# Expert tiles of two 128-slot halves, each half with its own expert, and the first layer's bias carried by a constant feature

## The chip, the core and the metric

The program runs on one core of a Trainium2 chip. TensorE (PE) does the matmuls, VectorE (DVE) and ScalarE (ACT) the elementwise work, GpSimd (POOL) sends rows by indirect DMAs, and SyncE (SP) issues nearly all other DMAs. Each engine has a sequencer that reads its own instruction stream in order, handles register and semaphore instructions itself, and passes the rest on to the engine. The metric is the time of one execution in microseconds (us), less is better.

## The reference

`x` is 4 sequences of 1024 tokens with 128 features. Three stages follow one another; each adds to `x`:

```python
x = x + 0.5 * ffn(layernorm(x))     # mixture of experts
x = x + lru(layernorm(x))           # linear recurrence along the sequence
x = x + 0.5 * ffn(layernorm(x))     # the same experts again

def ffn(x):                         # 8 experts, hidden size 512
    logits = x @ router_w.T + router_b
    topk_val, topk_idx = top_k(logits, 2)
    weights = softmax(topk_val)
    # for each of a token's two experts:
    h1, h2 = split(x @ w1[e].T + b1[e], 2)      # 2 * 512 columns
    y = (silu(h1) * h2) @ w2[e].T + b2[e]
    return sum of weight * y over the two experts
```

`layernorm` has no scale and no offset, so the 128 features of a normalised token sum to zero.

## The kernel before

A mixture stage (`f` is 0 or 1) first sorts: for each sequence `g` it normalises, computes logits on PE, picks two experts on DVE, ranks each token within its expert and computes a slot number; POOL then sends each token's row to its slot in a DRAM buffer (`rows`), once per chosen expert. An expert's slots lie together. A row holds 128 features as an fp16 high part and an fp16 low part, a destination and a weight. `tile_table` on DVE then lists, for each tile, the first row (`toff_i`) and the expert (`tex_i`). A tile is 256 slots of one expert, so each expert may end with a tile that is partly padding, and `NTILE` is 8192 / 256 + 7 = 39, for any routing.

Then comes the tile loop, with all five engines working on it and semaphores between them. For tile `t`:

- SP (`load`) reads the first row and the expert from the tables into registers, transposes the tile's rows from DRAM into `xt_t` (one of 4 buffers), loads destinations and weights (`meta`) and the expert's first bias (`bias`). In tiles 4 to 11 it also writes padding rows of one expert (`pad`).
- PE loads the expert's number from `tex_i` into a register. `up` then makes the 8 column blocks of the first layer (4 of the gate, 4 of the value, in 4 PSUM banks); each block is three matmuls with 256 moving columns (weight high part times data high part, times data low part, and weight low part times data high part). Each weight block's address is made from the expert's register. `down` of the tile before follows: for each of its two halves of 128 slots one matmul adds the second bias and 12 multiply the activations (stationary) by the second layer's weights (moving, 128 columns).
- ACT (`gates`) applies SiLU to a gate block with the bias as a per-partition operand; DVE (`activate`) adds the value's bias and multiplies; ACT (`act_high`) casts two blocks to fp16 and DVE (`act_low`) makes the low part; ACT (`weighted`) multiplies the finished `down` by the tokens' weights.
- POOL (`take_meta`, `send_y`) sends the result rows to their tokens by two indirect DMAs, and in the first tiles also the rest of the last sequence's rows.

The tiles are written out one by one where a table or a count needs it (`peel`) and otherwise in a hardware loop of 4 tiles per step (`expert_tiles`). During the tiles of `f` = 0 DVE also works on tables for the recurrence. `up` for tile `t` stands ahead of `down` for `t` - 1 on PE. The first layer's weights come from DRAM expert by expert into `wst` (two buffers); ACT scales and casts the high part (`weight_high`), DVE makes the low part (`weight_low`), and SP may refill the buffer.

Of the kernel before, what the change touches and what calls it, by code (L numbers as in the profile page):

```python
# [6 lines left out]
FP16 = mybir.dt.float16  # L7
I32 = mybir.dt.int32
# [10 lines left out]
SLOT = 256  # L19
NTILE = TOPK * TOK // SLOT + NE - 1  # L20
# [12 lines left out]
PEEL = 6  # L33
ROW_PEEL, LOAD_PEEL = 14, 18
AHEAD = 6
SEGS = BATCH * NE
WHOLE = [(TOPK * SEQ * (g + 1) - NE * (SLOT - 1) + SLOT - 1) // SLOT for g in range(BATCH - 1)]
FIRST_OF = [0] + WHOLE
# [8 lines left out]
def macaron_block(nc, x, nu_log, theta_log, b_re, b_im, c_re_t, c_im_t, d_vec, gamma_log,  # L47
                  router_t, router_b, w1_t, b1_t, w2_t, b2, out):
    ctx = ExitStack()
    with ctx:  # L50
# [6 lines left out]

        rows_dram = [nc.dram_tensor(f"rows{f}", [NE * REG + SLOT, ROWW], FP32, kind="Internal").ap() for f in range(2)]
        y_dram = [nc.dram_tensor(f"y{f}", [TOPK * TOK, P], FP32, kind="Internal").ap() for f in range(2)]
# [22 lines left out]
        bias = sb("bias", [P, STEP, 2 * HB])  # L82
# [3 lines left out]

        rev_i = sb("rev_i", [P, 2 * NE + NTILE], I32)
        rev_f = sb("rev_f", [P, 2 * NE + NTILE])
# [27 lines left out]
        reached = sb("reached", [P, NTILE, SEGS + 1])  # L116
        at_tile = sb("at_tile", [P, NTILE])
        tile_row = sb("tile_row", [P, NTILE])
        entry_i = sb("entry_i", [P, NTILE], I32)
# [3 lines left out]
        toff_i = sb("toff_i", [P, 2, NTILE], I32)  # L123
        tex_i = sb("tex_i", [P, 2, NTILE], I32)
        pad_i = sb("pad_i", [P, 2, NE], I32)
        padrow = sb("padrow", [P, 2, ROWW])
# [4 lines left out]
        xt_t = sb("xt_t", [P, STEP, 2, SLOT], FP16)  # L131
        gate = sb("gate", [P, HB, SLOT])
        act = sb("act", [P, HB, SLOT])
# [32 lines left out]
        acth = sb("acth", [P, BUFS, HB, SLOT], FP16)  # L166
        actl = sb("actl", [P, BUFS, HB, SLOT], FP16)
# [5 lines left out]
        logit_ps, rank_ps = bank[2], bank[3]  # L173

# [9 lines left out]
        s_b1u = sem("s_b1u")  # L184
# [22 lines left out]
        s_bias = [sem(f"s_bias{i}") for i in range(STEP)]  # L207
# [48 lines left out]
        def expert_tiles(eng, f, tile, peel=PEEL):  # L256

            def peeled(t):
                tile(t, t, lambda u: f * NTILE + t + u, lambda u, each: each * sent_before(f, t + u))

            steps = max(0, (NTILE - 1 - peel) // STEP)
            for t in range(peel):
                peeled(t)
            if steps == 0:
                return
            with eng.Fori(1, 1 + steps) as h:
                made = {}  # L270

                def value(step, const):
                    if (step, const) not in made:
                        made[step, const] = eng.snap(h * step + const)
                    return made[step, const]

                for t in range(peel, peel + STEP):
                    tile(t, value(STEP, t - STEP), lambda u: value(STEP, f * NTILE + t + u - STEP),
                         lambda u, each: value(each, each * (sent_before(f, t + u) - 1)))
            for t in range(peel + steps * STEP, NTILE):  # L280
                peeled(t)
# [5 lines left out]
        def _(sp):  # L287
# [12 lines left out]
            for e in range(NE):  # L300
                if e >= 2:

                    sp.wait_ge(s_wl, 2 * (e - 1))
                sp.dma_start(wst[:, e % 2, 0:2 * HID], w1_t[:, e, :]).then_inc(s_w[e % 2], 16)
                sp.dma_start(wst[:, e % 2, 2 * HID:], w2_t[:, e, :]).then_inc(s_w[e % 2], 16)

            for f in range(2):
# [3 lines left out]
                def pad(e):  # L311
                    row0 = sp.value_load(pad_i[0:1, f, e:e + 1], min_val=0, max_val=NE * REG - SLOT)
                    sp.dma_start(rows_dram[f][bass.ds(row0, SLOT), :].rearrange("(p r) w -> p r w", r=2),
                                 padrow[:, :, :]).then_inc(s_pad, 16)

                def load(t, s, n, dma):
                    row0 = sp.value_load(toff_i[0:1, f, bass.ds(s, 1)], min_val=0, max_val=NE * REG)
# [3 lines left out]
                    if t == FIRST_OF[BATCH - 1]:  # L321
# [3 lines left out]
                    wait(sp, s_up[HB - 1], n(1 - STEP))  # L325
                    sp.dma_start_transpose(xt_t[:, t % STEP, :, :], halves_dram[f][bass.ds(row0, SLOT), 0:2 * P])\  # L326
                        .then_inc(s_xt[t % STEP], 16)

                    wait(sp, s_dest, n(1 - STEP))
                    sp.dma_start(meta[:, t % STEP, :, :],  # L330
                                 rows_dram[f][bass.ds(row0, SLOT), P:].rearrange("(r p) w -> p r w", p=P))\
                        .then_inc(s_meta[t % STEP], 16)
                    expert = sp.value_load(tex_i[0:1, f, bass.ds(s, 1)], min_val=0, max_val=NE - 1)

                    wait(sp, s_act[HB - 1], n(1 - STEP))
                    sp.dma_start(bias[:, t % STEP, :].unsqueeze(1), b1g[:, bass.ds(expert, 1), :])\  # L336
                        .then_inc(s_bias[t % STEP], 16)
                    if STEP <= t < STEP + NE:
                        pad(t - STEP)
                    if t == STEP + NE:  # L340
                        sp.dma_start(rows_dram[f][NE * REG:NE * REG + SLOT, :].rearrange("(p r) w -> p r w", r=2),
                                     padrow[:, :, :]).then_inc(s_pad, 16)
# [912 lines left out]
```

## Time and profile before

| what | value |
|---|---|
| time, median of 3 runs | 624.6 us (622.54 to 626.53) |
| the profiled execution: its own time, its span | 628.84 us, 627.0 us |
| PE matmul, PE weight load, busy share of the span | 74%, 65% |
| DVE, ACT, POOL, busy share | 72%, 56%, 53% |
| chain that ended last, by engine | DVE 32%, ACT 22%, issue 16%, POOL 10%, SPq 8%, PE 5%, DMA 5% |

The span is from the first to the last instruction of the program in that one execution. A busy share counts an engine's own instructions; register, branch and semaphore instructions of its sequencer are not in it. "issue" in the chain is time in which an engine waited for nothing that the profile shows, "SPq" the queue of SP. Matmuls overlap, so the time of PE between two of them is read from the difference of their starts, not from the duration of one.

### The profile page before, as it was taken

How to read it: one execution, taken by the hardware profiler on the slowest of the kernel's cores; microseconds unless marked ns; L12 is line 12 of the kernel's file. 1: busy time of each engine (PE TensorE's matmuls, PEld its weight loads, DVE VectorE, ACT ScalarE, POOL GpSimd, SP SyncE). 2: the span in 40 equal slices, each digit the busy share in tenths (PEclk: the TensorE clock that was granted, in tenths of full speed). 3: DMA queues.
4: the chain of work that ended last, by engine and by line, in shares of the span. 5: the costliest groups of instructions: out<-in, count | busy, mean ns of one | idle time of the engine just before them, and what ended most of it. 6: DMA issues, size and time to landing. Idle time of an engine off the chain costs nothing.

```text
span 627.0 us, 16453 instructions
## 1 busy us (share of the span) xinstructions
PE 461.4 (74%) x4576; PEld 407.8 (65%) x4577; DVE 449.8 (72%) x1336; ACT 351.3 (56%) x798; POOL 334.5 (53%) x463
## 2 busy tenths in 40 slices
PE   2543038999999999983688894409889999999910
PEld 1433027888887788773587884308778988989910
DVE  6897966777777877763969989456665777777725
ACT  4658335676666666662506642317766777777710
POOL 1277777876544455551000377774875556556630
PEclk9999999999999999996687898559999999999955
DMA  6143533433222222205200011123443333223128
GB/s 198 70 148 103 162 97 86 100 96 86 60 62 60 41 50 50 45 14 168 101 2 0 14 52 47 57 60 62 96 100 86 64 65 64 53 52 66 33 94 307
DMA packets 94524, 49.71 MB, mean 79 GB/s; under 512 B 81902, under 2 KB 84720, under 8 KB 94484
## 3 DMA queue, kind: packets, MB, share of 16 engines
q1 hardware_dynamic: 85396, 32.31, 20.9%
q0 software_dynamic: 9088, 16.94, 8.6%
q8 instruction: 16, 0.26, 0.2%
q14 instruction: 24, 0.20, 0.1%
HBM read 17.25 MB, written 23.24 MB: 65 GB/s over the span
## 4 chain that ended last, share of the span: by engine, by line
DVE 32%; ACT 22%; issue 16%; POOL 10%; SPq 8%; PE 5%; DMA 5%; ACTq 1%; DVEq 0%; POOLq 0%
DVE act L959 11%; POOL rows L393 9%; ACT acth L529 8%; ACT gate L521 7%; ACT yout L539 5%; DVE actl L965 4%; DMA yin<-y 3%; DVE bn L630 2%; SPq L326 2%; DVE xres L885 2%; PE bank L1125 2%; ACT xn L452 1%; PE bank L1039 1%; SPq L330 1%; SPq L336 1%
## 5 line engine op out<-in xcount | busy, mean ns | idle before, releaser
L414 POOL DMA_INDIRECT y<-yout,dest x156 | 165.0, 1057 | 139.8 <-ACT yout L539 109.9
L393 POOL DMA_INDIRECT rows<-rows,slot_i x128 | 137.4, 1073 | 129.6 <-DVE slot_i L708 91.2
L1147 PE MATMUL bank<-xt_t,w1h 128*128 128x256 f16 x624 | 172.5, 276 | 36.4 <-DMA xt_t<-rows 30.5
L1148 PE MATMUL bank<-xt_t,w1h 128*128 128x256 f16 x624 | 172.2, 276 | 0.0
L1149 PE MATMUL bank<-xt_t,w1l 128*128 128x256 f16 x624 | 172.0, 276 | 0.0
L965 DVE TENSOR_TENSOR actl<-act,acth 128x512 f16<-128x512 f32 x156 | 108.7, 697 | 75.8 <-ACT acth L529 75.7
L959 DVE SCALAR_TENSOR_TENSOR act<-bank,bias,gate 128x256 f32<-128x256 f32 x312 | 138.3, 479 | 31.4 <-ACT gate L521 30.2
L529 ACT CAST acth<-act 128x512 f16<-128x512 f32 x156 | 96.4, 618 | 100.5 <-DVE act L959 88.1
L521 ACT ACTIVATE gate<-bank,bias 128x256 f32<-128x256 f32 x312 | 131.3, 477 | 27.7 <-PE bank L1149 22.6
L1164 PE MATMUL bank<-w2h,acth 128*128 x624 | 123.3, 224 | 0.0
L1166 PE MATMUL bank<-w2h,actl 128*128 x624 | 122.6, 221 | 0.0
L1165 PE MATMUL bank<-w2l,acth 128*128 x624 | 122.4, 220 | 0.0
L1147 PEld LDWEIGHTS bank<-xt_t,w1h 128*128 x624 | 61.5, 99 | 49.2 <-issue 41.0
L452 ACT ACTIVATE xn<-xres,shift,rstd 128x128 f32<-128x128 f32 x96 | 38.2, 481 | 61.5 <-DVE shift L653 61.5
L1029 PE MATMUL bank<-ident,xn 128*128 128x128 f32 x96 | 22.4, 382 | 61.5 <-ACT xn L452 61.5
L1149 PEld LDWEIGHTS bank<-xt_t,w1l 128*128 x624 | 61.7, 99 | 8.0
L1148 PEld LDWEIGHTS bank<-xt_t,w1h 128*128 x624 | 61.7, 99 | 6.7
L1164 PEld LDWEIGHTS bank<-w2h,acth 128*128 128x128 f16 x624 | 60.9, 98 | 5.6
L1165 PEld LDWEIGHTS bank<-w2l,acth 128*128 128x128 f16 x624 | 61.0, 98 | 0.7
L1166 PEld LDWEIGHTS bank<-w2h,actl 128*128 128x128 f16 x624 | 61.1, 98 | 0.0
L1029 PEld LDWEIGHTS bank<-ident,xn 128*128 128x128 f32 x96 | 15.3, 194 | 65.6 <-ACT xn L452 54.5
L539 ACT ACTIVATE yout<-bank,weight 128x128 f32<-128x128 f32 x156 | 48.3, 359 | 9.8 <-PE bank L1166 6.7
(199 smaller groups left out, 558.5 us busy)
## 6 DMA issues: line engine op xcount, KB each, us to landing
yin<-y SPq DMA_DIRECT2D x16, 512.0 KB, 4.5
wst<-in_w_t SPq DMA_DIRECT2D x8, 512.0 KB, 3.7
y<-yout,dest POOLq DMA_INDIRECT x156
rows<-padrow SPq DMA_DIRECT2D x18, 130.0 KB
xres<-in_x SPq DMA_DIRECT2D x8, 256.0 KB, 4.4
wst<-in_w_t SPq DMA_DIRECT2D x8, 256.0 KB, 4.1
rows<-rows,slot_i POOLq DMA_INDIRECT x128, 2.3
out<-xres SPq DMA_DIRECT2D x4, 512.0 KB, 6.4
```

The costliest lines, as they stand in the source:

```text
L393: pool.indirect_dma_start(out=rows_dram[f], out_offset=bass.IndirectOffsetOnAxis(ap=slot_i[:, k, f, g, t:t + 1], axis=0), in_=rows[:, k, g ...
L414: pool.indirect_dma_start(out=y_dram[f], out_offset=bass.IndirectOffsetOnAxis(ap=dest[:, t % STEP, r:r + 1], axis=0), in_=yout[:, t % STEP ...
L521: nc.scalar.activation(gate[:, j, :], up_ps[j][:, 0:SLOT], ACT.Silu, scale=1.0 / WS, bias=bias[:, t % STEP, j:j + 1]).then_inc(s_gate[j], 1)
L529: nc.scalar.copy(acth[:, t % BUFS, 2 * half:2 * half + 2, :], act[:, 2 * half:2 * half + 2, :]).then_inc(s_acth[half], 1)
L959: V.scalar_tensor_tensor(act[:, j, :], up_ps[j][:, SLOT:], bias[:, t % STEP, HB + j:HB + j + 1], gate[:, j, :], ALU.add, ALU.mult).then_in ...
L965: V.tensor_tensor(actl[:, t % BUFS, h2, :], act[:, h2, :], acth[:, t % BUFS, h2, :], ALU.subtract).then_inc(s_actl[half], 1)
L1147: T.matmul(o, w1h[:, bass.ds(at, P)], xt_t[:, t % STEP, 0, :], start=True, stop=False)
L1148: T.matmul(o, w1h[:, bass.ds(at, P)], xt_t[:, t % STEP, 1, :], start=False, stop=False)
L1149: ins = T.matmul(o, w1l[:, bass.ds(at, P)], xt_t[:, t % STEP, 0, :], start=False, stop=True)
L1164: T.matmul(o, acth[:, t % BUFS, c, rs], w2h[:, bass.ds(at[c], P)], start=False, stop=False)
L1165: T.matmul(o, acth[:, t % BUFS, c, rs], w2l[:, bass.ds(at[c], P)], start=False, stop=False)
L1166: ins = T.matmul(o, actl[:, t % BUFS, c, rs], w2h[:, bass.ds(at[c], P)], start=False, stop=(c == HB - 1))
```

## The change

`SLOT` becomes 128, and a tile (`PAIR`, 256 slots) is two halves that each have a first row and an expert of their own. There are 64 + 8 = 72 halves, so 36 tiles. With that:

- `up` has a loop over the two halves inside each column block: 48 matmuls of 128 columns instead of 24 of 256, with weight addresses from the half's own expert register. In `down` each half uses its own expert's register too. PE loads two expert numbers per tile.
- SP reads two first rows and issues two transposes and two `meta` loads per tile. There is no `bias` load and no read of the expert on SP.
- The first bias goes into the product: the last feature of a row is replaced by the constant 1, and since features sum to zero its weights are subtracted from those of the other 127 features. PE makes these differences from `wst` with a constant matrix `dif_t`, two fp32 matmuls of 512 columns per expert (`weight_differences`); ACT and DVE read them from PSUM. The bias itself is put into the last row of `w1h` and `w1l` through DRAM. `gates` then has no bias operand and `activate` is a plain product.
- `tile_table` works with one half per partition instead of a grid of 39 x 33 values, and one matmul (`entry` by the identity) turns the list into a row.
- All tiles are written out on every engine; the hardware loops are gone.

On PE, one column block of `up` in the second tile (`act0` and `xt1` are the semaphores for a free bank and for landed rows). ISA and REGISTER_ALU are register instructions. Before:

```order
L1132 TENSOR_LOAD tex_i
L1147 ISA [waits s_act0,s_xt1]
L1147 MATMUL bank<-xt_t,w1h 128x256
L1148 MATMUL bank<-xt_t,w1h 128x256
L1149 REGISTER_ALU
L1149 MATMUL bank<-xt_t,w1l 128x256
```

Now, with the first half whole and the beginning of the second:

```order
L1150 TENSOR_LOAD tex_i x2
L1167 ISA [waits s_act0,s_xt1]
L1167 MATMUL bank<-xt_t,w1h 128x128
L1168 MATMUL bank<-xt_t,w1h 128x128
L1169 REGISTER_ALU
L1169 MATMUL bank<-xt_t,w1l 128x128
L1167 ISA
```

The two register instructions stood ahead of three matmuls of 256 columns, and now stand ahead of three of 128.

On PE, in `down`, the place where the first half of the slots ends and the second begins. Before:

```order
L1164 ISA
L1164 MATMUL bank<-w2h,acth 128x128
L1165 REGISTER_ALU
L1165 MATMUL bank<-w2l,acth 128x128
L1166 MATMUL bank<-w2h,actl 128x128
L1162 MATMUL bank<-b2p,ones 128x128
L1164 MATMUL bank<-w2h,acth 128x128
L1165 MATMUL bank<-w2l,acth 128x128
```

Now:

```order
L1185 ISA
L1185 MATMUL bank<-w2h,acth 128x128
L1186 REGISTER_ALU
L1186 MATMUL bank<-w2l,acth 128x128
L1187 MATMUL bank<-w2h,actl 128x128
L1182 ISA
L1182 MATMUL bank<-b2p,ones 128x128
L1185 ISA
L1185 MATMUL bank<-w2h,acth 128x128
L1186 REGISTER_ALU
L1186 MATMUL bank<-w2l,acth 128x128
```

Before, the second half used the addresses that the first had made; now it makes its own. Over the whole program PE's stream has 1872 ISA, 1728 REGISTER_ALU and 144 TENSOR_LOAD instructions, that is 26, 24 and 2 per tile.

On SP, the load of one tile that waits for a buffer (`up3`: the transposed rows of four tiles ago are used; `dest`: their destinations are taken). Before:

```order
L317 TENSOR_LOAD toff_i
L317 ISA x2
L326 ISA [waits s_up3]
L326 DMA_TRANSPOSE xt_t<-rows 128x2x256
L330 ISA [waits s_dest]
L330 DMA meta<-rows 128x2x2
L333 TENSOR_LOAD tex_i
L333 ISA x2
L336 ISA [waits s_act3]
L336 DMA bias<-b1g 128x8
```

Now:

```order
L321 TENSOR_LOAD toff_i
L321 ISA x2
L321 TENSOR_LOAD toff_i
L321 ISA x2
L326 ISA [waits s_up3]
L326 DMA_TRANSPOSE xt_t<-rows 128x2x128
L326 ISA
L326 DMA_TRANSPOSE xt_t<-rows 128x2x128
L331 ISA [waits s_dest]
L331 DMA meta<-rows 128x2
L331 ISA
L331 DMA meta<-rows 128x2
```

Four DMAs stand where three stood, and two table reads as before.

The core of the diff:

```diff
-SLOT = 256
-NTILE = TOPK * TOK // SLOT + NE - 1
+SLOT = 128
+PAIR = 2 * SLOT
+NHALF = TOPK * TOK // SLOT + NE
+NTILE = NHALF // 2
...
-        def expert_tiles(eng, f, tile, peel=PEEL):
...
+        def expert_tiles(f, tile):
+
+            for t in range(NTILE):
+                tile(t, f * NTILE + t)
...
+            sp.wait_ge(s_b1, 2)
+            for i in range(2):
+                sp.dma_start(b1_dram[i], b1hl[:, i, :]).then_inc(s_b1row, 16)
+            sp.wait_ge(s_b1row, 32)
+            for i, w1 in enumerate((w1h, w1l)):
+                sp.dma_start(w1[P - 1:P, :], b1_dram[i].rearrange("(o r) n -> o (r n)", o=1)).then_inc(s_b1put, 16)
...
+                    for r in range(2):
+                        sp.dma_start_transpose(xt_t[:, t % STEP, r, :, :], halves_dram[f][bass.ds(row0[r], SLOT), 0:2 * P])\
+                            .then_inc(s_xt[t % STEP], 16)
...
             def weight_high(e):
+                for c in range(2):
+                    at = e * 2 * HID + c * WCHUNK
+                    act_e.wait_ge(s_wd, 2 * e + c + 1)
+                    nc.scalar.mul(w1h[0:P - 1, at:at + WCHUNK], dif_ps[(2 * e + c) % 4][0:P - 1, :], WS)\
+                        .then_inc(s_wh, 1)
...
-                V.scalar_tensor_tensor(act[:, j, :], up_ps[j][:, SLOT:], bias[:, t % STEP, HB + j:HB + j + 1],
-                                       gate[:, j, :], ALU.add, ALU.mult).then_inc(s_act[j], 1)
+                V.tensor_tensor(act[:, j, :], up_ps[j][:, PAIR:], gate[:, j, :], ALU.mult).then_inc(s_act[j], 1)
...
+            def weight_differences(e):
+
+                pe.wait_ge(s_w[e % 2], 32 * (e // 2 + 1))
+                for c in range(2):
+                    i = 2 * e + c
+                    if i == 3:
+
+                        pe.wait_ge(s_b1, 2)
+                    if i >= 4:
+
+                        pe.wait_ge(s_wl, 3 * (e - 2) + c + 1)
+                    T.matmul(dif_ps[i % 4][0:P - 1, :], dif_t[:, 0:P - 1], wst[:, e % 2, c * WCHUNK:(c + 1) * WCHUNK],
+                             start=True, stop=True).then_inc(s_wd, 1)
...
                 rank(0, g)
+                if g == 0:
+                    pe.wait_ge(s_dif_t, 1)
+                for e in (2 * g, 2 * g + 1):
+                    weight_differences(e)
...
-                        o = up_ps[j][:, half * SLOT:(half + 1) * SLOT]
-                        T.matmul(o, w1h[:, bass.ds(at, P)], xt_t[:, t % STEP, 0, :], start=True, stop=False)
-                        T.matmul(o, w1h[:, bass.ds(at, P)], xt_t[:, t % STEP, 1, :], start=False, stop=False)
-                        ins = T.matmul(o, w1l[:, bass.ds(at, P)], xt_t[:, t % STEP, 0, :], start=False, stop=True)
+                        for r in range(2):
+                            o = up_ps[j][:, half * PAIR + r * SLOT:half * PAIR + (r + 1) * SLOT]
+                            w_h, w_l = [w[:, half * HID + j * P:][:, bass.ds(at[r], P)] for w in (w1h, w1l)]
+                            T.matmul(o, w_h, xt_t[:, t % STEP, r, 0, :], start=True, stop=False)
+                            T.matmul(o, w_h, xt_t[:, t % STEP, r, 1, :], start=False, stop=False)
+                            ins = T.matmul(o, w_l, xt_t[:, t % STEP, r, 0, :], start=False, stop=True)
...
+                    pe.wait_ge(s_wl, 3 * NE)
+                    pe.wait_ge(s_b1put, 16 * 2)
```

## Rows read from the trace of the kernel before

**Rows 1.** First and last matmuls of both tile stages, PE timeline: start, length, what.

```profile
87.90 0.39 PE L1147 MATMUL bank<-xt_t,w1h 128*128 128x256 f16 x1 [13.15 <-DMA xt_t<-rows]
...
283.30 0.31 PE L1166 MATMUL bank<-w2h,actl 128*128 x1
...
421.88 0.39 PE L1147 MATMUL bank<-xt_t,w1h 128*128 128x256 f16 x1 [11.67 <-DMA xt_t<-rows]
...
597.94 0.23 PE L1162 MATMUL bank<-b2p,ones 128*128 x1 [2.20 <-DVE actl L965]
...
600.49 0.31 PE L1166 MATMUL bank<-w2h,actl 128*128 x1
```

**Rows 2.** ACT timeline, one tile of the second stage.

```profile
502.61 0.62 ACT L539 ACTIVATE yout<-bank,weight 128x128 f32<-128x128 f32 x2
...
504.58 0.62 ACT L529 CAST acth<-act 128x512 f16<-128x512 f32 x1 [0.26 <-DVE act L959]
...
506.35 0.62 ACT L529 CAST acth<-act 128x512 f16<-128x512 f32 x1 [0.78 <-DVE act L959]
506.88 0.62 ACT L539 ACTIVATE yout<-bank,weight 128x128 f32<-128x128 f32 x2
```

**Rows 3.** PE timeline: the end of an `up`, a whole `down`, the next `up`.

```profile
520.79 0.27 PE L1149 MATMUL bank<-xt_t,w1l 128*128 128x256 f16 x1
520.90 0.22 PE L1162 MATMUL bank<-b2p,ones 128*128 x1
...
521.12 0.23 PE L1164 MATMUL bank<-w2h,acth 128*128 x1
...
521.36 0.23 PE L1164 MATMUL bank<-w2h,acth 128*128 x1
...
521.59 0.23 PE L1164 MATMUL bank<-w2h,acth 128*128 x1
...
521.82 0.22 PE L1162 MATMUL bank<-b2p,ones 128*128 x1
...
522.49 0.22 PE L1166 MATMUL bank<-w2h,actl 128*128 x1
522.97 0.28 PE L1147 MATMUL bank<-xt_t,w1h 128*128 128x256 f16 x1 [0.26 <-issue]
```

**Rows 4.** Line L1164: its matmuls and its register instructions, min/median/max ns.

```profile
L1164 PE MATMUL bank<-w2h,acth x624: 217/220/312, 95.9 to 600.3; 128*128 x156
L1164 PEldq FUSED_REGOPS  x312: 46/46/46, 95.8 to 598.7; - x156
```

**Rows 5.** Line L1132: reads of an expert's number by PE's sequencer, ns.

```profile
L1132 PEldq TENSOR_LOAD <-tex_i x98: 296/303/563, 87.1 to 594.8; - x98
```

**Rows 6.** Windows: busy time of PE, PEld, DVE, ACT, POOL, then PEclk.

```profile
100.00:104.00 4.00, 1.87 (x31) 1.67 (x29) 1.08 (x5) 1.72 (x5) 2.45 (x7) 1.00 0.32 69
...
428.00:597.00 169.00, 159.85 (x1882) 144.86 (x1879) 117.88 (x228) 123.84 (x304) 105.97 (x158) 1.00 0.31 66
```

**Rows 7.** SP's queue: transposes of tiles with padding, then of tiles without.

```profile
456.16 1.23 SPq L326 DMA_TRANSPOSE xt_t<-rows  x1
...
461.14 1.23 SPq L326 DMA_TRANSPOSE xt_t<-rows  x1
...
485.01 1.24 SPq L326 DMA_TRANSPOSE xt_t<-rows  x1
...
488.91 1.23 SPq L326 DMA_TRANSPOSE xt_t<-rows  x1
```

**Rows 8.** DVE timeline: the table's grid operations, second stage.

```profile
412.08 1.50 DVE L733 TENSOR_TENSOR reached<-rev_f,first 128x1287 f32<-128x1287 f32 x1
...
416.67 0.20 DVE L737 TENSOR_TENSOR at_tile<-at_tile,tile_row 128x39 f32<-128x39 f32 x1
```

**Rows 9.** PE timeline: four fp32 transposes of 128 columns during sorting.

```profile
33.46 1.12 PE L1029 MATMUL bank<-ident,xn 128*128 128x128 f32 x4 [7.18 <-ACT xn L452]
```

More of the change, by code:

```diff
@@ L323, in load @@
                         sp.wait_ge(s_pad, 16 * (NE + 1) * (f + 1))
[L325 to L337, printed above, removed]
+                    row0 = [sp.value_load(toff_i[0:1, f, 2 * t + r:2 * t + r + 1], min_val=0, max_val=NE * REG)
+                            for r in range(2)]
+                    wait(sp, s_up[HB - 1], n + 1 - STEP)
+                    for r in range(2):
+                        sp.dma_start_transpose(xt_t[:, t % STEP, r, :, :], halves_dram[f][bass.ds(row0[r], SLOT), 0:2 * P])\
+                            .then_inc(s_xt[t % STEP], 16)
+                    wait(sp, s_dest, n + 1 - STEP)
+                    for r in range(2):
+                        sp.dma_start(meta[:, t % STEP, r, :], rows_dram[f][bass.ds(row0[r], SLOT), P:])\
+                            .then_inc(s_meta[t % STEP], 16)
                     if STEP <= t < STEP + NE:
@@ L575, in _, with tile @@
                 act_e.wait_ge(s_tab, f + 1)
-                expert_tiles(act_e, f, tile)
-                t = NTILE - 1
-                weighted(t, lambda u: f * NTILE + t + u, lambda u, each: each * sent_before(f, t + u))
+                def tile(t, n):
+                    gates(t, 0, n)
+                    gates(t, 1, n)
+                    gates(t, 2, n)
+                    act_high(t, 0, n)
+                    gates(t, 3, n)
+                    act_high(t, 1, n)
+                    if t >= 1:
+                        weighted(f, t - 1, n - 1)
+                expert_tiles(f, tile)
+                weighted(f, NTILE - 1, f * NTILE + NTILE - 1)
         @block.vector
@@ L1129, in cx, with experts_of, up @@
                         ins.then_inc(s_cx, 1)
-            def expert_of(f, s):
-                return nc.values_load(tex_i[0:1, f, bass.ds(s, 1)], engines=[mybir.EngineType.PE], min_val=0,
-                                      max_val=NE - 1,
-                                      skip_runtime_bounds_check_because="VectorE made the table's experts: "
-                                      "0 .. NE, and at most NE - 1")
-            def up(e_reg, t, n, landed):
+            def experts_of(f, t):
+                return [nc.values_load(tex_i[0:1, f, 2 * t + r:2 * t + r + 1], engines=[mybir.EngineType.PE], min_val=0,
+                                       max_val=NE - 1,
+                                       skip_runtime_bounds_check_because="VectorE made the table's experts: "
+                                       "0 .. NE, and at most NE - 1") for r in range(2)]
+            def up(t, n, landed, experts):
+                at = [pe.snap(e * (2 * HID)) for e in experts]
                 pe.wait_ge(s_xt[t % STEP], landed)
```

251 lines of the change are left out of this document (114 added, 137 removed).

## The prediction

> **What bounds the kernel now.** I read the windows first, to find the stages, then the timelines of one tile on each engine, then the lines of PE's stream. The two tile stages hold most of the time. PE works on tiles from 87.90 to 283.30 us and from 421.88 to 600.49 us [rows 1], 195.4 and 178.6 us, which is 5.01 and 4.58 us for each of the 39 tiles. Outside of them stand the sorting, the recurrence and the final sums, which the change touches at a few places only.
>
> Inside a tile of the second stage ACT's rows show a relay: from one `yout` to the next 506.88 - 502.61 = 4.27 us pass, and twice in it ACT stands idle until DVE has finished `act`, 0.26 and 0.78 us [rows 2]. So ACT and DVE set the pace by handing blocks to each other. PE is close behind. In `up`, matmuls of 256 columns follow each other every 0.11 us (520.79 to 520.90), so 24 take 2.64 us; from the start of the following `down` to the next `up` 522.97 - 520.90 = 2.07 us pass [rows 3]. That makes 4.7 us in this tile, which has the loop's step in it, and less in the three others of a step.
>
> The rows that decide this case are in the middle of that `down`. Its two halves have the same 13 matmuls, but the first runs slower: its groups of three start at 521.12, 521.36, 521.59 and 521.82, so 0.235 us per group, while the 12 steps from 521.82 to 522.49 of the second half take 0.67 us, 0.056 us each or 0.167 us per group [rows 3]. What differs is the sequencer's work. Line L1164 has 624 matmuls and only 312 register instructions [rows 4]: the first half makes the weight addresses, with two register instructions per group, and the second uses them again. I read from this that PE's sequencer needs about 0.235 us for two such instructions (not the 46 ns that stand as the duration of one), and that the matmuls it passes on meanwhile cost it next to nothing. In `up` the same two instructions stand ahead of three matmuls of 256 columns, which keep the array busy for 0.33 us; there the sequencer runs ahead and nothing is seen of it.
>
> **The change part by part.** PE's stream. After the change every group of `up` is three matmuls of 128 columns, 0.167 us of array time by the second half of `down` [rows 3], behind the same two register instructions, 0.235 us. The array then waits for the sequencer in all groups: 16 in `up` and 8 in `down`, since the second half of `down` makes its own addresses too. I take 0.24 us, the slowest of the three differences in [rows 3], because nothing is left to even out a late one: `up` 16 x 0.24 = 3.84 us; `down` 2 x (0.12 for the bias matmul with its one register instruction + 4 x 0.24) = 2.16 us. The two reads of expert numbers come on top. One takes 0.303 us [rows 5], so two are at least 0.61 us; dearer than 1.15 us they hardly are, since that is what one read and the whole loop step take in the trace, from the last slow group at 521.82 to 522.97 [rows 3]. The loop step goes away, so I take 0.85 us, two reads with the gaps around them. Together 6.85 us, say 6.9 us per tile (lower bound 24 x 0.23 + 0.24 + 0.61 = 6.4, upper 24 x 0.25 + 0.24 + 1.15 = 7.4).
>
> On the price of such a read the Trainium skill, page "DMA: Bandwidth & Descriptors", section "Latency and other measured facts", says that a `tensor_load` has a floor of about 600 ns. The trace shows 303 ns at the median and 296 at the least [rows 5], so it does not agree here, and I keep the trace's value.
>
> What lies under 6.9 us. ACT and DVE need 4.27 us per tile by their relay [rows 2], and `gates` without a bias operand and `activate` as a plain product can only leave that or lower it; both fit into the cover, as do DVE's tables in the first stage, by which its tiles are 0.43 us longer on average [rows 1]. POOL is busy 105.97 of 169 us [rows 6]. SP's tile takes 488.91 - 485.01 = 3.90 us without padding and 461.14 - 456.16 = 4.98 us with it [rows 7]. It loses the bias load with its gap, some 0.7 us, and gains one `meta` load, 0.6 us with the gap, and one transpose. The trace has no transpose of 128 rows; at worst one takes as long as one of 256, 1.23 us [rows 7], with a gap 1.4. That gives 5.2 us, 6.3 with padding, at worst, and about 4.6 and 5.7 if half the rows took half the time; either is under 6.9, so the cover holds. In an `up` the banks are free long before PE asks for them, because the relay is faster than PE.
>
> Fewer tiles. 36 x 6.9 = 248.4 us per stage. To that add the wait for the last tile's activations, 2.3 us (2.20 us of idle PE in [rows 1]), and about 1.4 us because the first `up` meets the low clock: its 48 matmuls at twice 0.056 us take 5.3 us in place of 3.84. So 252.1 us per stage, 56.7 more than 195.4 in the first and 73.5 more than 178.6 in the second.
>
> Start of the second stage. The three grid operations of the table, 412.08 to 416.67 us [rows 8], become operations on 33 values of about 0.2 us each (the small one at 416.67 in [rows 8] takes that), and a matmul with its copy: about 1.4 us for 4.6, a gain of 3.2. Against it, PE's first tile now waits for two table reads and two transposes in a row, 0.3 + 1.4 us more. Net -1.5 us.
>
> Start of the first stage. It waits for the weights of the last expert. The change puts two fp32 matmuls of 512 columns into each expert's path, and 512 fp32 columns take about 1.1 us at this point (four times 128 in 1.12 us, [rows 9]). PE also waits there for `wst`, ahead of the next sequence's logits, so lateness is passed on from sequence to sequence. At least it is one expert's 2.2 us less the 1.5 gained at the table; were the two experts of each of four sequences fully in the way, it would be 8 x 2.2 - 1.5 = 16 us. Most of PE's time is idle there (it waited 13.15 us for the first tile, [rows 1]), so I take +3.5 us. The way of the first bias through DRAM runs while the last weights are made.
>
> The sum: 56.7 + 73.5 + 3.5 - 1.5 = 132.2 us on the profiled execution's 628.84, 761 us. The median of the runs lies 4.2 us under that execution, so the forecast is 757 us.
>
> **The rivals.** (1) The sequencer is not the bound: the slow first half of `down` would come from something else, as the wait for the last activations ahead of it, and register instructions would be hidden in the new groups too. Then a tile keeps its pitch and three of 39 fall away: 3 x (5.01 + 4.58) = 28.8 us less, 2 us for the starts, 598 us. Against it speaks that the slow steps are even over the half and end exactly where the register instructions end [rows 3, 4].
>
> (2) The sequencer is not the bound and SP is: with the worst transposes 28 x 5.2 + 8 x 6.3 = 196 us per stage, which is no change in the first stage and 17 us more in the second: about 644 us, slower. It decides only if PE's tile is shorter than SP's 5.2 us, and [rows 3] gives PE more than that.
>
> (3) The clock falls. With the array waiting for the sequencer, the granted clock could go to its lower level, 1.2 of 2.4 GHz. Then the matmuls are the bound again: 74 at 0.112 us are 8.3 us per tile, 36 x 8.3 + 3.7 = 302.5 us per stage, and 624.6 + 107 + 124 + 2 = 858 us. Against it: from 100 to 104 us PE had 31 matmuls in 4 us and the clock stayed at 1.00 [rows 6]; 74 in 6.9 us are 43 in 4 us.
>
> (4) Reads of the expert's number cost twice as much when they stand back to back and nothing is queued ahead of them: 0.6 us more per tile, 72 x 0.6 = 43 us on top of the forecast, 800 us. Against it: 98 reads have 303 ns at the median, those of the written-out tiles among them [rows 5]. The floor that the Trainium skill gives in "DMA: Bandwidth & Descriptors" would come out here.
>
> **How the numbers follow.** I give the forecast 0.85, the first rival 0.06, the second 0.03, the third 0.04 and the fourth 0.02. The bounds of the tile, 6.4 and 7.4 us, are 36 us either way over 72 tiles, but both take every part at its end; the start of the first stage adds up to 12. Between them, 725 to 795 us holds about 8 in 10. A measurement of this kernel tells about 1% from no change. Faster by over 1% is the first rival, 0.06; within 1% would need the tile's loss to equal the saving of three tiles, 0.01; slower 0.93.
>
> **What would show it.** In the profile after, PE's starts in `up` come in threes, 0.056 us apart inside and 0.235 to 0.24 us from group to group; the pitch from tile to tile is 6.9 us in both stages; ACT and DVE wait for PE's `up`, and the idle time of ACT ahead of `acth` gives way to idle time ahead of `gate`; the granted clock stays at 1.00 in the tiles. I am wrong if the groups of `up` follow each other every 0.17 us, or if PE waits for landed rows in most tiles, or if the clock's share in the stages is well under 1.

## The result, and the profile after

The changed kernel takes 777.29 us (median of 10 runs, 774.66 to 781.82), the kernel before 625.85 us beside it (10 runs, 622.54 to 627.59). The ratio is 1.2424, with a 95% interval of 1.2392 to 1.2455: 24% slower. The forecast was 757 us, with a range of 725 to 795.

The page of the changed kernel: the span, the busy times, two rows of the slices and the chain that ended last. PE has 63% of the chain, where DVE had 32% and ACT 22% before, and the granted clock is at 9 or more in all slices in the midst of the tiles.

```profile
span 772.5 us, 20441 instructions
...
PE 595.1 (77%) x6041; PEld 463.0 (60%) x6041; DVE 418.4 (54%) x1311; ACT 334.7 (43%) x759; POOL 298.8 (39%) x439
...
PE   3654399889889888984688943698898899889860
...
PEclk9865589999999999998698885699999999999995
...
PE 63%; DVE 16%; issue 9%; DMA 6%; ACT 3%; SPq 2%; POOL 1%; POOLq 0%; DVEq 0%; ACTq 0%
```

The timeline of PE, with the first and the last matmuls of both tile stages and the first matmul of the last `down`, answers to [rows 1] (the line numbers are now those of the changed kernel: `up` has L1167 to L1169, `down` L1182 to L1187).

```profile
96.76 0.28 PE L1167 MATMUL bank<-xt_t,w1h 128*128 128x128 f16 x1 [3.29 <-DMA xt_t<-rows]
...
353.51 0.22 PE L1187 MATMUL bank<-w2h,actl 128*128 x1
...
489.76 0.29 PE L1167 MATMUL bank<-xt_t,w1h 128*128 128x128 f16 x1 [6.31 <-DMA xt_t<-rows]
...
744.01 0.22 PE L1187 MATMUL bank<-w2h,actl 128*128 x1
744.34 0.23 PE L1182 MATMUL bank<-b2p,ones 128*128 x1
...
746.61 0.22 PE L1187 MATMUL bank<-w2h,actl 128*128 x1
```

From these the whole difference of the spans, 772.5 - 627.0 = 145.5 us, falls into five parts:

| part | before | after | change | forecast |
|---|---|---|---|---|
| first tile stage | 195.40 | 256.75 | +61.4 | +56.7 |
| second tile stage | 178.61 | 256.85 | +78.2 | +73.5 |
| ahead of the first stage | 87.90 | 96.76 | +8.9 | +3.5 |
| between the stages | 138.58 | 136.25 | -2.3 | -1.5 |
| behind the second stage | 26.51 | 25.89 | -0.6 | 0 |

Inside a tile, the timeline of PE answers to [rows 3]. Shown are the first matmuls of groups of three in `up`, the bias matmul and first matmuls of groups in `down`, and the next `up`.

```profile
559.97 0.23 PE L1167 MATMUL bank<-xt_t,w1h 128*128 128x128 f16 x1
560.03 0.22 PE L1168 MATMUL bank<-xt_t,w1h 128*128 128x128 f16 x1
560.09 0.22 PE L1169 MATMUL bank<-xt_t,w1l 128*128 128x128 f16 x1
560.21 0.23 PE L1167 MATMUL bank<-xt_t,w1h 128*128 128x128 f16 x1
...
560.44 0.23 PE L1167 MATMUL bank<-xt_t,w1h 128*128 128x128 f16 x1
...
560.83 0.23 PE L1167 MATMUL bank<-xt_t,w1h 128*128 128x128 f16 x1
...
563.09 0.23 PE L1182 MATMUL bank<-b2p,ones 128*128 x1
563.21 0.23 PE L1185 MATMUL bank<-w2h,acth 128*128 x1
...
563.45 0.23 PE L1185 MATMUL bank<-w2h,acth 128*128 x1
...
565.30 0.22 PE L1187 MATMUL bank<-w2h,actl 128*128 x1
566.19 0.23 PE L1167 MATMUL bank<-xt_t,w1h 128*128 128x128 f16 x1 [0.67 <-issue]
```

Matmuls of a group stand 0.06 us apart, groups 0.24 us, with the last matmul of one group 0.12 us ahead of the first of the next (560.09 to 560.21): the array waits, and the profile names no engine for it, only "issue". Now and then a step is longer (0.39 us, 560.44 to 560.83). Over all warm groups of `up` the median step is 0.237 us and the mean 0.251.

ACT's timeline, one tile of the second stage, answers to [rows 2]. From one `yout` to the next 572.75 - 565.63 = 7.12 us pass. `gate`, which is not among the waits of [rows 2], now waits for PE's `up`.

```profile
565.63 0.63 ACT L538 ACTIVATE yout<-bank,weight 128x128 f32<-128x128 f32 x2 [0.81 <-PE bank L1187]
567.30 0.38 ACT L520 ACTIVATE gate<-bank 128x256 f32<-128x256 f32 x1 [1.04 <-PE bank L1169]
568.28 0.38 ACT L520 ACTIVATE gate<-bank 128x256 f32<-128x256 f32 x1 [0.60 <-PE bank L1169]
...
572.75 0.63 ACT L538 ACTIVATE yout<-bank,weight 128x128 f32<-128x128 f32 x2 [0.83 <-PE bank L1187]
```

The instructions of single lines, with minimum, median and maximum in ns, answer to [rows 4, 5, 7]: register instructions of `down` (now as many as its matmuls), PE's reads of an expert's number, SP's issues of transposes.

```profile
L1185 PEldq FUSED_REGOPS  x576: 46/46/46, 105.7 to 746.3; - x192
...
L1150 PEldq TENSOR_LOAD <-tex_i x144: 296/302/500, 95.5 to 737.2; - x144
...
L326 SPq DMA_TRANSPOSE xt_t<-rows x144: 1167/1189/2287, 91.8 to 714.7; - x144
```

The windows answer to [rows 6] (busy time of PE, PEld, DVE, ACT, POOL, then the granted clock). In both stages the clock is at its full 2.4 GHz, 1.00.

```profile
102.70:350.00 247.30, 222.94 (x2573) 171.47 (x2571) 129.17 (x357) 114.51 (x279) 89.47 (x148) 1.00 0.19 43
496.00:744.00 248.00, 223.56 (x2575) 171.81 (x2574) 105.56 (x212) 114.84 (x279) 88.62 (x147) 1.00 0.19 43
```

DVE's timeline answers to [rows 8]: the table's grid operation of 1.50 us is one of 0.25 us.

```profile
482.15 0.25 DVE L729 SCALAR_TENSOR_TENSOR reached<-first,rev_f,step_of 128x33 f32<-128x33 f32 x1
```

PE's timeline ahead of the first stage answers to [rows 9]: two experts' weight differences (four matmuls, 3.77 us) wait for a transfer into `wst`, and the last sequence's logits stand behind them.

```profile
68.33 3.77 PE L1076 MATMUL bank<-wst,dif_t 128*127 128x512 f32 x4 [4.08 <-DMA wst<-in_w_t]
71.90 1.88 PE L1035 MATMUL bank<-rwt,xnt 128*128 128x8 f32 x16
```

### The profile page after: what moved, and what is told of

Its sections match the earlier page's. It is cut to its first block, busy times and chain, and to the rows that moved or that the text cites. A ratio compares the mean times of both kernels' runs of the same rounds, so it can differ in the third digit from the quotient of the medians.

```text
span 772.5 us, 20441 instructions
## 1 busy us (share of the span) xinstructions
PE 595.1 (77%) x6041; PEld 463.0 (60%) x6041; DVE 418.4 (54%) x1311; ACT 334.7 (43%) x759; POOL 298.8 (39%) x439
## 4 chain that ended last, share of the span: by engine, by line
PE 63%; DVE 16%; issue 9%; DMA 6%; ACT 3%; SPq 2%; POOL 1%; POOLq 0%; DVEq 0%; ACTq 0%
PE bank L1167 20%; PE bank L1169 10%; PE bank L1168 9%; PE bank L1186 8%; PE bank L1185 7%; PE bank L1187 4%; DMA yin<-y 2%; DVE bn L630 2%; ACT xn L445 2%; PE bank L1182 2%; DVE xres L887 1%; PE bank L1143 1%; DMA wst<-in_w_t 1%; DMA xt_t<-rows 1%; DVE mv L633 1%
## 5 line engine op out<-in xcount | busy, mean ns | idle before, releaser
L1167 PE MATMUL bank<-xt_t,w1h 128*128 128x128 f16 x1152 | 264.5, 230 | 57.9 <-issue 47.5
L407 POOL DMA_INDIRECT y<-yout,dest x144 | 140.5, 976 | 316.9 <-ACT yout L538 293.8
L1168 PE MATMUL bank<-xt_t,w1h 128*128 128x128 f16 x1152 | 255.2, 222 | 0.0
L1169 PE MATMUL bank<-xt_t,w1l 128*128 128x128 f16 x1152 | 254.7, 222 | 0.0
L963 DVE TENSOR_TENSOR act<-bank,gate 128x256 f32<-128x256 f32 x288 | 121.7, 423 | 223.1 <-ACT gate L520 220.3
L520 ACT ACTIVATE gate<-bank 128x256 f32<-128x256 f32 x288 | 110.4, 384 | 185.4 <-PE bank L1169 174.1
L1167 PEld LDWEIGHTS bank<-xt_t,w1h 128*128 x1152 | 112.0, 97 | 130.9 <-issue 72.7
L386 POOL DMA_INDIRECT rows<-rows,slot_i x128 | 129.4, 1011 | 128.1 <-DVE slot_i L708 89.7
L968 DVE TENSOR_TENSOR actl<-act,acth 128x512 f16<-128x512 f32 x144 | 99.7, 692 | 50.3 <-ACT acth L528 49.3
L1187 PE MATMUL bank<-w2h,actl 128*128 x576 | 125.1, 217 | 0.0
L1168 PEld LDWEIGHTS bank<-xt_t,w1h 128*128 x1152 | 115.5, 100 | 0.0
L1169 PEld LDWEIGHTS bank<-xt_t,w1l 128*128 x1152 | 112.1, 97 | 5.4
L528 ACT CAST acth<-act 128x512 f16<-128x512 f32 x144 | 88.4, 614 | 43.4 <-DVE act L963 43.4
L1187 PEld LDWEIGHTS bank<-w2h,actl 128*128 128x128 f16 x576 | 55.1, 96 | 0.0
```

What stands on the lines that cost most here:

```text
L386: pool.indirect_dma_start(out=rows_dram[f], out_offset=bass.IndirectOffsetOnAxis(ap=slot_i[:, k, f, g, t:t + 1], axis=0), in_=rows[:, k, g ...
L407: pool.indirect_dma_start(out=y_dram[f], out_offset=bass.IndirectOffsetOnAxis(ap=dest[:, t % STEP, r:r + 1], axis=0), in_=yout[:, t % STEP ...
L520: nc.scalar.activation(gate[:, j, :], up_ps[j][:, 0:PAIR], ACT.Silu, scale=1.0 / WS)\
L528: nc.scalar.copy(acth[:, t % BUFS, 2 * half:2 * half + 2, :], act[:, 2 * half:2 * half + 2, :]).then_inc(s_acth[half], 1)
L963: V.tensor_tensor(act[:, j, :], up_ps[j][:, PAIR:], gate[:, j, :], ALU.mult).then_inc(s_act[j], 1)
L968: V.tensor_tensor(actl[:, t % BUFS, h2, :], act[:, h2, :], acth[:, t % BUFS, h2, :], ALU.subtract).then_inc(s_actl[half], 1)
```

## The experiments

The theory to be tested, S, is the prediction's: two register instructions ahead of each group of three matmuls take PE's sequencer about 0.25 us, more than the 0.167 us that three matmuls of 128 columns keep the array. Its rivals on PE are M, that matmuls of 128 columns with a weight load each are slow by themselves, and C, that tiles written out one by one are slow to fetch.

### e1: fixed experts on PE

```diff
-                return [nc.values_load(tex_i[0:1, f, 2 * t + r:2 * t + r + 1], ...) for r in range(2)]
+                return [(2 * t + r) % NE for r in range(2)]
...
-                at = [pe.snap(e * (2 * HID)) for e in experts]
+                at = [e * (2 * HID) for e in experts]
```

> The changed kernel, but PE takes a fixed expert for each half (the number of the half, modulo 8), so that every weight address stands in the instruction and PE has no register instruction and no read of an expert's number in its tiles. It leaves out the choice of the expert by the table on PE; the number of matmuls, of weight loads and of bytes is that of the changed kernel. Theory S (the two register instructions ahead of each group of three set the pace, 0.252 us per group): the pitch of a tile falls from 7.15 us to what comes next, 74 matmuls at 0.056 us and the gaps, 4.15 us, or the relay of ACT and DVE, 4.3 us, or SP's queue with up to 5.2 us; the time is between 575 and 640 us. Theory M (matmuls of 128 columns, each behind a weight load of its own, are slow by themselves) and theory C (tiles that are written out one by one are slow to fetch): no change, 777 us.

Measured: 667.18 us (one run). M and C fall: the same 74 matmuls per tile, with the same weight loads and all written out, now stand 0.056 us apart in `up` and `down`, without a step between the groups. But the time lies over the range that S gave. PE's timeline, from the end of an `up` to the next, shows why: PE waits for landed rows.

```profile
602.04 0.22 PE L1165 MATMUL bank<-xt_t,w1h 128*128 128x128 f16 x1
602.10 0.22 PE L1166 MATMUL bank<-xt_t,w1l 128*128 128x128 f16 x1
602.16 0.22 PE L1179 MATMUL bank<-b2p,ones 128*128 128x128 f16 x1
...
603.55 0.22 PE L1184 MATMUL bank<-w2h,actl 128*128 128x128 f16 x1
605.53 0.23 PE L1164 MATMUL bank<-xt_t,w1h 128*128 128x128 f16 x1 [1.76 <-DMA xt_t<-rows]
```

The chain of the page names the engine that the transfers come from, SP's queue:

```profile
SPq 44%; DVE 20%; issue 11%; PE 9%; DMA 9%; ACT 4%; POOL 2%; POOLq 0%; DVEq 0%
```

SP's queue in the same stretch has no idle time left. A tile takes 606.71 - 600.69 = 6.02 us there and the next 4.94 us; over the whole stage it is 5.6 us, the 8 tiles that write padding among them.

```profile
600.69 3.24 SPq L326 DMA_TRANSPOSE xt_t<-rows  x2
604.13 0.98 SPq L331 DMA_DIRECT2D meta<-rows  x2
606.71 2.50 SPq L326 DMA_TRANSPOSE xt_t<-rows  x2
609.41 0.96 SPq L331 DMA_DIRECT2D meta<-rows  x2
611.65 1.54 SPq L326 DMA_TRANSPOSE xt_t<-rows  x1
```

The 1.3 to 1.6 us between the rows shown are the two reads of the table with their register instructions.

So the expectation missed on the second bound: it allowed SP up to 5.2 us for every tile, and SP took 5.6 on average. The 5.2 left out the 8 tiles with padding; with them the prediction's own sum for SP gives 196 / 36 = 5.4 us.

### e2: both halves share one expert on PE

```diff
-                at = [pe.snap(e * (2 * HID)) for e in experts]
+                at = [pe.snap(experts[0] * (2 * HID))] * 2
```

> The changed kernel, but the second half of each tile uses the first half's expert on PE: one read of an expert's number per tile, and one pair of register instructions ahead of six matmuls of 128 columns. It leaves out the second half's own expert. Matmuls and weight loads are as many as in the changed kernel, register instructions half. Theory S: a group of six keeps the array busy for 0.333 us and its two register instructions take 0.252 us, so up is bound by the array again, 8 x 0.333 = 2.7 us, and down is 4 groups at 0.252 us, 12 matmuls at 0.056 us and the bias, 1.9 us; with one read and the gaps 4.8 to 5.2 us per tile, 610 to 640 us. Theories M and C: no change, 777 us.

Measured: 682.09 us (one run). With half the register instructions and the same matmuls the array is no longer held up: the median `up` takes 2.63 us from its first to its last matmul, as in e1, and 3.90 in the changed kernel. The range failed for e1's reason: SP's queue holds the tile at 5.8 us and has 50% of the chain.

### e3: short matmuls in the kernel before

```diff
-                        o = up_ps[j][:, half * SLOT:(half + 1) * SLOT]
-                        T.matmul(o, w1h[:, bass.ds(at, P)], xt_t[:, t % STEP, 0, :], start=True, stop=False)
...
+                        w_h, w_l = [w[:, bass.ds(at, P)] for w in (w1h, w1l)]
+                        for r in range(2):
+                            o = up_ps[j][:, half * SLOT + r * P:half * SLOT + (r + 1) * P]
+                            T.matmul(o, w_h, xt_t[:, t % STEP, 0, rs], start=True, stop=False)
...
```

> The kernel before, in which each matmul of up with 256 moving columns is split into two of 128 columns with the same weight address: twice the matmuls and weight loads in up (48 per tile), register instructions as before, the loop as before. Theory S: a pair of register instructions now stands ahead of six matmuls, 0.333 us of array time, so nothing changes: within 1% of the kernel before. Theory M: up takes what it takes in the changed kernel, some 4 us in place of 2.7, and the time rises to over 700 us.

Measured: 627.71 us beside 626.12; the ratio is 1.0012 (0.9980 to 1.0043). PE has only 10% of the chain here, so the time alone could hide a slower `up`. But `up` takes 2.63 us at the median from its first to its last matmul here too, as in e1, and 3.90 in the changed kernel. Twice the matmuls and weight loads in `up` cost nothing as long as the register instructions stay as they are. M falls a second time, in the other kernel.

### e4: all of the change but the halves

```diff
-SLOT = 128
-PAIR = 2 * SLOT
-NHALF = TOPK * TOK // SLOT + NE
-NTILE = NHALF // 2
+SLOT = 256
+PAIR = SLOT
+NTILE = TOPK * TOK // SLOT + NE - 1
+NHALF = NTILE
```

The loops over the two halves on PE and SP, with the second address, transpose and load, go with it.

> All of the change except the halves: the bias through the product, the list of tiles on partitions and the tiles written out, but a tile is 256 slots of one expert as before, 39 tiles, with 24 matmuls of 256 columns in up, one read of the expert on PE and one transpose on SP. Theory S: up is bound by the array again, and the rest of the change costs or gains little: a pitch of 4.2 to 4.5 us per tile, 590 to 625 us. Theory C (the written-out tiles are what costs): over 740 us. If the weight differences cost more than the 9 us by which the changed kernel starts its first tile later, it shows here too.

Measured: 606.54 us beside 626.12, a ratio of 0.9672 (0.9613 to 0.9731). Without the halves the rest of the change makes the kernel faster by 3.3%, although its first tile starts at 97.86 us, 10 us later than before. The second stage takes 163.2 us for 39 tiles, 178.6 before, and the first 182.8, 195.4 before. The ACT timeline of the second has a tile of 506.10 - 502.03 = 4.07 us, where [rows 2] had 4.27.

```profile
502.03 0.62 ACT L538 ACTIVATE yout<-bank,weight 128x128 f32<-128x128 f32 x2
...
506.10 0.62 ACT L538 ACTIVATE yout<-bank,weight 128x128 f32<-128x128 f32 x2
```

In this stage the bound has moved from the relay of ACT and DVE to PE's matmuls. The window of the second stage shows PE busy for 154.63 of 155.00 us:

```profile
420.00:575.00 155.00, 154.63 (x1895) 143.85 (x1892) 112.03 (x230) 112.97 (x303) 105.79 (x163) 1.00 0.34 74
```

From the second tile on, every one of the 36 pitches of PE is 4.07 us, which is `up` with 2.62 us and `down` with 1.45 us without a gap between them.

### e5: PE's part of the halves alone

```diff
-                        w_h, w_l = [w[:, half * HID + j * P:][:, bass.ds(at, P)] for w in (w1h, w1l)]
+                        for r in range(2):
+                            w_h, w_l = [w[:, half * HID + j * P:][:, bass.ds(at[r], P)] for w in (w1h, w1l)]
```

> The kernel of e4 with PE's part of the halves alone: up is split into matmuls of 128 columns, each group of three with weight addresses made afresh from a register of its own, and PE reads the tile's expert number twice, once per half. SP, the tiles (39 of one expert) and all else are as in e4. Theory S: PE's stream is that of the changed kernel, so its pitch is too, 7.13 us: 39 x 7.13 = 278 us per stage in place of 182.8 and 163.2, together 606.4 + 95 + 115 = 817 us. Against it: if the two transposes per tile had a part in the 7.15 us, the pitch comes out shorter, down to SP's 4 us and PE's 4.7 with the two reads, 630 us.

Measured: 820.09 us (one run), stages of 278.3 and 278.4 us, a mean pitch of 7.15 us. The second read of the expert's number and `down` with addresses of its own for each half go with the cut shown. Nothing but PE's stream was changed against e4, and the pitch of the changed kernel is back to 0.01 us. The chain is PE's again:

```profile
PE 66%; DVE 15%; issue 9%; DMA 4%; ACT 3%; SPq 1%; POOL 1%; POOLq 0%; DVEq 0%; ACTq 0%
```

### e6: SP's part of the halves alone

```diff
-                    row0 = sp.value_load(toff_i[0:1, f, t:t + 1], min_val=0, max_val=NE * REG)
+                    row0 = [sp.value_load(toff_i[0:1, f, t:t + 1], min_val=0, max_val=NE * REG) for r in range(2)]
...
+                    for r in range(2):
+                        sp.dma_start_transpose(xt_t[:, t % STEP, r, :, :],
+                                               halves_dram[f][r * P:, :][bass.ds(row0[r], P), 0:2 * P])\
+                            .then_inc(s_xt[t % STEP], 16)
```

> The kernel of e4 with SP's part of the halves alone: two reads of the tile's first row, two transposes of 128 rows and two loads of destinations and weights per tile, everything else as in e4. Theory Q (an issue of a transpose holds SP's queue as long for 128 rows as for 256, and SP is the second bound, right behind PE's registers): 39/36 of the stages of e1, 219 us each in place of 182.8 and 163.2, together 606.4 + 36 + 55 = 697 us, with a tile of 5.3 us without padding. Rival: what held e1 at 5.6 us per tile is in PE or in the relay, and SP's work is hidden in e4's 4.2 us: 606 us.

Measured: 700.1 us (one run), stages of 220.3 and 217.1 us. Theory Q holds: SP's part alone makes the kernel 12% slower than before. The chain of its page:

```profile
SPq 51%; DVE 19%; issue 11%; DMA 7%; PE 6%; ACT 4%; POOL 1%; POOLq 0%; ACTq 0%; DVEq 0%
```

and the line of its transposes, minimum, median and maximum in ns:

```profile
L326 SPq DMA_TRANSPOSE xt_t<-rows x156: 1167/1188/2367, 94.9 to 661.3; - x156
```

An issue of a transpose holds the queue for 1.19 us with 128 rows and for 1.23 with 256 [rows 7], so that two halves cost twice a whole. PE's part and SP's part do not add: in the changed kernel the longer of the two sets the pitch, and e5 less three tiles in each stage is 820.09 - 6 x 7.15 = 777.2 us, where the changed kernel takes 777.29. That it agrees to 0.1 us is luck: the two profiled spans, 818.4 and 772.5 us, lie 45.9 us apart and not 42.9, mostly because e5's first tile starts 2.15 us later.

### e7: the kernel before, written out

```diff
         def expert_tiles(eng, f, tile, peel=PEEL):
+            peel = NTILE
```

> The kernel before with all 39 tiles of a stage written out on every engine, no hardware loop; the biases stay operands of ACT and DVE. It tells which part of e4's gain is the loop's. Theory L (the loop's step, once in four tiles, is what e4 saves in the second stage): 605 to 615 us. Theory B (the bias operands are: 477 for 384 ns in gate and 479 for 423 in act, four times per tile in the relay): within 1% of the kernel before.

Measured: 628.45 us beside 626.46, a ratio of 1.0033 (1.0008 to 1.0058). Writing the tiles out brings nothing, so C has no support here either, and e4's gain is not the loop's. What differs between e7 and e4 inside the tiles are the operands. Lines of `gate` and `act`, with busy time and mean ns, first of e7:

```profile
L522 ACT ACTIVATE gate<-bank,bias 128x256 f32<-128x256 f32 x312 | 132.0, 477 | 27.3 <-PE bank L1150 26.0 <-DMA bias<-b1g 0.8
L960 DVE SCALAR_TENSOR_TENSOR act<-bank,bias,gate 128x256 f32<-128x256 f32 x312 | 137.6, 478 | 35.0 <-ACT gate L522 33.4 <-issue 0.2
```

and of e4:

```profile
L520 ACT ACTIVATE gate<-bank 128x256 f32<-128x256 f32 x312 | 109.4, 385 | 22.6 <-PE bank L1168 21.0 <-issue 1.1
L963 DVE TENSOR_TENSOR act<-bank,gate 128x256 f32<-128x256 f32 x312 | 122.1, 419 | 26.0 <-ACT gate L520 24.3 <-issue 0.5
```

Each gate block is 92 ns and each value block 59 ns shorter. In the second stage the median pitch of PE falls from 4.28 us (e7) to 4.07, and the mean, without the first tile, from 4.47 to 4.07. At 4.07 us PE's matmuls are the bound (e4), so the pitch does not show how much faster the relay has become. That the mean falls by more fits SP's shorter tile (no `bias` load, which leaves fewer late tiles), but no run parts that from the operands.

### e8: the next sequence's logits ahead of the weight differences

```diff
+            logits(0, 0)
             for g in range(BATCH):
-                logits(0, g)
                 if g + 1 < BATCH:
                     transpose_rows(g + 1)
                 rank(0, g)
+                if g + 1 < BATCH:
+                    logits(0, g + 1)
```

> The kernel of e4, but in the first sort PE computes the next sequence's logits ahead of the weight differences of the two experts, not behind them. Theory W (the logits of the last sequence, and with them the table, wait on PE behind a matmul that waits for a transfer into the weights' buffer): the last sequence's logits start 10 us earlier, the table is ready some 6 us earlier, and the first tile starts at 91 to 93 us in place of 97.9: 600 us. Rival: the transfers of the last experts' weights set the start of the first tile anyway, and nothing changes: 606 us.

Measured: 599.99 us beside 626.46, a ratio of 0.9576 (0.9550 to 0.9602), the fastest version here. PE's timeline of e8:

```profile
60.01 3.58 PE L1035 MATMUL bank<-rwt,xnt 128*128 128x8 f32 x16 [0.34 <-ACT xnt L459]
63.44 3.76 PE L1076 MATMUL bank<-wst,dif_t 128*127 128x512 f32 x4
...
83.65 6.45 PE L1076 MATMUL bank<-wst,dif_t 128*127 128x512 f32 x8
92.75 0.39 PE L1168 MATMUL bank<-xt_t,w1h 128*128 128x256 f16 x1 [2.65 <-issue]
```

The last sequence's logits start at 60.01 us in place of 73.35 in e4, 13 us earlier where 10 were expected, and the first tile at 92.75 in place of 97.86. The order on PE was worth 5.1 us; the rest of e4's lateness against the kernel before, 4.9 us, is left, with 6.45 us of differences for the last two experts standing just ahead of the tiles.

## Why the prediction was right, and where its sizes were off

**The bound.** The step on which all rests, that PE's sequencer needs 0.235 to 0.24 us for the two register instructions of a group and that nothing hides them once a group is three matmuls of 128 columns, is shown: e1 takes them away and e2 halves them, and `up` falls to 2.63 us with the same matmuls; e3 has the short matmuls without more register instructions, and nothing changes; e5 brings PE's part alone, with SP as it was, and the pitch of 7.15 us is back. The first rival is refuted by this. The third needed the clock to fall, and it stayed at 1.00.

One row was a weaker witness than I took it for. [Rows 3] show a first half of `down` at 0.235 us per group, but in the second stage of the kernel before the median of 117 such steps is 0.168 us, and only in the first stage it is 0.237 (differences of the starts at L1164). Nor are the slow steps of [rows 3] even over the half, as the prediction says of them: behind the same register instructions the first group stands only 0.17 us ahead of the second (L1164 at 520.95 and 521.12). Where the sequencer has a lead over the array, register instructions are hidden. The changed kernel shows this at the start of its stages. In the first `up` the granted clock is 0.50, that is 1.2 GHz, and the matmuls stand 0.107 us apart, longer than the sequencer needs; when it has risen, the groups follow each other every 0.167 us from 102.75 to 103.42 us, behind the same register instructions, and stand 0.237 us apart only after that. That the lead is gone in the new groups is what the prediction had right.

**The tile.** `up`, from its first matmul to the bias matmul, takes 4.02 us on average over the warm tiles (3.84 forecast), `down` 2.26 (2.16), the two reads 0.86 (0.85): 7.14 us per tile for 6.85. The step that was mis-sized is "0.24 us, the slowest of the three differences": the median is 0.237 us, but of 1473 steps between groups of one `up` or of one half of `down` (those from 102.7 to 354 us and from 496 to 747 us) 350 are over 0.255 us, with 0.30 us on average, and the mean is 0.25. A tile of 7.14 us for the rounded 6.9 makes 36 x 0.24 = 8.6 us more per stage; measured are 4.7 (256.8 for 252.1). About 2 us came back at the end, where the forecast had a wait of 2.3 us for the last activations: PE's starts are 0.33 us apart there, 744.01 to 744.34, since `up` has become so slow that ACT and DVE keep up with it. The other 2 us lie at the two ends of a stage, by the starts of PE's tiles. The forecast has 0.85 us for two reads in each of the 36 tiles. But the second tile starts 5.09 us behind the first in both stages, and that is the cold `up` alone (5.3 forecast), with no time for reads to be seen; and none stand behind the last tile. These two places are 1.7 us, the cold `up` 0.2 us.

The price of a read, 302 ns at the median over 144 reads, two in a row among them, leaves nothing of the fourth rival. The Trainium skill, page "DMA: Bandwidth & Descriptors", section "Latency and other measured facts", has a floor of about 600 ns for a `tensor_load`; the measured value is half of that here too.

**SP.** The second rival had its mechanism right and its size nearly, 196 us per stage by the worst transposes, and 202.6 and 201.4 us in e1. It was not the bound, since PE's tile is longer, but it stands right behind it. Even free register instructions would have left the halves slower than before by 6.6% (e1).

**Start of the first stage.** +3.5 us forecast, +8.9 measured, inside the bounds of 0.7 to 16. The step "lateness is passed on from sequence to sequence" was named, and its price was taken too low: e8 shows that 5.1 us of it, on e4, are the logits' place behind the differences. If they are worth as much in the changed kernel, 3.8 us are left, near the 3.5 forecast; no run moved the logits there. One part that the prediction put at nothing has a price, the way of the first bias through DRAM. SP waits for the bias rows to land in DRAM and issues their way back at 89.70 and 90.00 us, so the first transposes, which stand behind them, start at 91.85, 3.9 us after DVE has finished `toff_i` at 87.96; before, it was 0.9 us (83.39 to 84.32). And it is the landed rows that the first matmul waits for, at 96.76, not the weights of the last expert, as the prediction has it: these are finished at 95.43 (`w2l` on DVE), and before at 87.06 for a first matmul at 87.90. So the bias's way can have cost 1.3 us at most.

**Fewer tiles.** Three tiles saved are worth 3 x 4.1 to 4.6 us per stage at e4's pitch. For a gain, a tile of two halves would have to stay under 39/36 of e4's 4.07 us, 4.4 us in the second stage. SP alone needs 5.6, PE 7.14.

**Start of the second stage.** -2.3 us for -1.5; the table's operation fell from 1.50 to 0.25 us as expected. The parts of the small difference were not tested.

## What to carry to other kernels

In these runs an instruction that computes an address cost nothing only while the matmuls behind it kept the array longer than the sequencer needed for it, or while the sequencer still had a lead. So compare, per group of matmuls, the register instructions with the columns: here two of them are worth 0.24 us, four and a bit matmuls of 128 columns, and halving the columns per address turned a hidden cost into the bound. A transpose split in two cost SP's queue two issues of 1.19 us for one of 1.23, so count the issues and not the bytes. And a change with several parts should be timed part by part: here the halves cost 28% and hid that the rest of the change, above all the biases in the product, gains 3%, and 4% with the logits moved ahead. After such a gain look for the bound again: in e4's second stage it is PE's matmuls, and a still faster relay would bring nothing there.

## What the runs showed of the hardware that was not expected

- SP's queue is held as long by an issue of a transpose of 128 rows (1.19 us at the median) as by one of 256 (1.23 us), and some of either kind hold it for 1.9 us and more. What makes these long was not tried.
- Late groups on PE come about once in 1.0 us, and not with the banks or the tiles but with the count of instructions. Of 336 distances between two late places in the warm stretches of the changed kernel (a step over 0.02 us longer than the median of its kind), 257 are 30 to 33 instructions of PE's stream, weight loads and register instructions counted. In `up`, with 8 instructions per group, that is every fourth group (560.44, 561.54, 562.55 us). e1, with the same matmuls and no register instructions, has no such steps in the stretch shown. What delays them stays open.
- Without a bias operand ACT's SiLU of 256 columns takes 385 ns for 477, and DVE's product of two operands 419 ns for 478 with the bias added. For ACT the Trainium skill, page "ScalarE: Activation LUTs", section "What ACT_TABLE_LOAD costs", has about 93 ns for each such per-partition operand; the 92 ns measured here agree.
